# Another choice of squares on ScalarE, and the residual sum x + x1 stored from the key stage

## What was changed

ScalarE squares groups 1, 3 and 7 of a key step in place of 0, 2 and 7, and VectorE's squares and ScalarE's relu of group 0 move in their engines' order. x is loaded into its own two tiles; VectorE writes x1 beside it, GpSimd adds the two, and the sum is stored where x1 was stored. In the value stage the load of x and the add of x to x1 go away, and the remaining add comes after the product. One tile of f_w_value (number 2) is loaded later, when the last sigmoid(fr) is stored, and is used last.

```diff
-    ACT_SQ = (0, 2, 7)
+    ACT_SQ = (1, 3, 7)
     def c_x_load(e, k):
-        if k >= 3:
-            e.wait_ge(C_ap, k - 2)
-            e.wait_ge(C_so[k % 3], 16 * (k // 3))
-        e.dma_start(x1t[k % 3], x_h[...]).then_inc(C_x[k % 3], 16)
+        if k >= 2:
+            e.wait_ge(C_so[k % 2], 16 * (k // 2))
+        e.dma_start(xin[k % 2], x_h[...]).then_inc(C_x[k % 2], 16)
-    def c_x1_store(e, k):
-        ...
+    def c_xs_store(e, k):
+        e.wait_ge(C_xs, k + 1)
+        e.dma_start(xs_tm[128 * k:128 * k + 128, :], xin[k % 2]).then_inc(C_so[k % 2], 16)
+
+    def c_xs(e, k):
         e.wait_ge(C_x1, 2 * k + 2)
+        e.tensor_tensor(xin[k % 2], xin[k % 2], x1t[k % 2], ALU.add).then_inc(C_xs, 1)
     def c_gpsimd(e):
         ...
             if i < NC - 1:
+                c_xs(e, 2 * i + 2)
+                c_xs(e, 2 * i + 3)
                 c_factors(e, i + 1)
         ...
-                for j in range(3):
+                for j in range(2):
                     fwv_load(e, j)
         ...
+        for q in range(2):
+            e.wait_ge(C_ro[q], 16 * NC)
+        fwv_load(e, 2)
     def c_vector(e):
         ...
                 w_scan(e, v + 1)
+            c_relu2(e, i, 0)
+            if w:
                 w_ratio(e, v + 1)
                 w_y(e, v)
-            c_relu2(e, i, 1)
+            c_relu2(e, i, 2)
             if w:
                 w_scan(e, v + 2)
-            c_relu2(e, i, 3)
-            if w:
                 w_y(e, v + 1)
                 w_ratio(e, v + 2)
     def c_scalar(e):
         ...
                 c_sums(e, i + 1, 0)
             if w:
                 w_recip(e, v)
+            c_relu(e, i, 0)
             if more:
                 c_sums(e, i + 1, 1)
-            c_relu(e, i, 0)
             c_relu(e, i, 1)
             if more:
                 c_apply(e, i + 1, 0)
                 c_apply(e, i + 1, 1)
+                c_xs_store(e, 2 * i + 2)
+                c_xs_store(e, 2 * i + 3)
     def p_sync(e):
         ...
-            e.dma_start(sq[s], x1_tm[r, :]).then_inc(P_s[s], 16)
+            e.dma_start(sq[s], xs_tm[r, :]).then_inc(P_s[s], 16)
             e.dma_start(sfq[s], sfr_tm[r, :]).then_inc(P_r[s], 16)
-            if q >= 2:
-                e.wait_ge(P_to[s], 16 * (q // 2))
-                e.wait_ge(P_ev, q - 1)
-            e.dma_start(y1q[s], x_h[r, :]).then_inc(P_x[s], 16)
     def p_tensor(e):
         ...
-        for c in range(NP):
+        for k, c in enumerate(P_ORDER):      # (0, 1, 3, 4, 5, 6, 7, 2)
     def p_vector(e):
         ...
-            e.scalar_tensor_tensor(sq[s], sq[s], 1.0, y1q[s], ALU.mult, ALU.add).then_inc(P_v, 1)
```

More of the change, by code:

```diff
@@ L53, in build @@
     y_d = dram("y_d", [NA, 128, DC, 512], BF16)
-    x1_tm = dram("x1_tm", [T, D], F32)
+    xs_tm = dram("xs_tm", [T, D], F32)
     fk2_d = dram("fk2_d", [NC, 128, FC // 2, 2, 256], BF16)
@@ L58, in build @@
     y1_bf = dram("y1_bf", [T, D], BF16)
-    COLS = 52224
+    COLS = 52992
     sb = stack.enter_context(nc.sbuf_tensor("arena", [128, COLS], F32))
@@ L123, in build @@
     X0 = Y0 + 24576
-    assert X0 + 10776 == COLS
+    assert X0 + 11544 == COLS
     xn = f32v(X0, DC, 513)
@@ L129, in build @@
     dn2 = [f32v(X0 + 2056 + 256 * j, 256) for j in range(2)]
[L130 to L133, removed]
+    xin = [f32v(X0 + 2568 + 1024 * j, 1024) for j in range(2)]
+    x1t = [f32v(X0 + 4616 + 1024 * j, 1024) for j in range(2)]
+    rt2 = [f32v(X0 + 6664 + 1024 * j, 1024) for j in range(2)]
+    fst = [bf16v(X0 + 8712 + 512 * j, 2, 4, 128) for j in range(4)]
+    sfs = [bf16v(Z0 + 4672 + 512 * j, 1024) for j in range(2)]
     d2s, dvs, ers = stg[0:2], stg[2:4], stg[4:7]
@@ L152, in build @@
     W_nd, W_ln, W_y, W_o = sem("W_nd"), sem("W_ln"), sem("W_y"), sems("W_o", 2)
-    C_y, C_x, C_so = sems("C_y", 2), sems("C_x", 3), sems("C_so", 3)
+    C_y, C_x, C_so = sems("C_y", 2), sems("C_x", 2), sems("C_so", 2)
+    C_xs = sem("C_xs")
     C_wo, C_x1, C_st, C_pl, C_ap = (sem("C_" + n) for n in ("wo", "x1", "st", "pl", "ap"))
@@ L336, in c_first_loads @@
         c_x_load(e, 1)
-        c_x_load(e, 2)
     def a_gpsimd(e):
@@ L379, in a_gpsimd @@
         w_init(e, u)
+        c_xs(e, 0)
+        c_xs(e, 1)
         c_factors(e, 0)
@@ L649, in a_last_r @@
                 c_apply(e, 0, 1)
+                c_xs_store(e, 0)
+                c_xs_store(e, 1)
         w_recip(e, u + 2)
         w_recip(e, u + 3)
-    ACT_SQ = (0, 2, 7)
+    ACT_SQ = (1, 3, 7)
     def wait_square(e, n):
@@ L671, in c_x_load @@
     def c_x_load(e, k):
-        if k >= 3:
-            e.wait_ge(C_ap, k - 2)
-            e.wait_ge(C_so[k % 3], 16 * (k // 3))
-        e.dma_start(x1t[k % 3], x_h[128 * k:128 * k + 128, :]).then_inc(C_x[k % 3], 16)
+        if k >= 2:
+            e.wait_ge(C_so[k % 2], 16 * (k // 2))
+        e.dma_start(xin[k % 2], x_h[128 * k:128 * k + 128, :]).then_inc(C_x[k % 2], 16)
     def c_y_load(e, i):
@@ L681, in c_y_load @@
         e.dma_start(yc2[i % 2], y_d[i // 2, :, :, h:h + 256]).then_inc(C_y[i % 2], 16)
-    def c_x1_store(e, k):
+    def c_xs_store(e, k):
+        e.wait_ge(C_xs, k + 1)
+        e.dma_start(xs_tm[128 * k:128 * k + 128, :], xin[k % 2]).then_inc(C_so[k % 2], 16)
+    def c_xs(e, k):
         e.wait_ge(C_x1, 2 * k + 2)
-        e.dma_start(x1_tm[128 * k:128 * k + 128, :], x1t[k % 3]).then_inc(C_so[k % 3], 16)
+        e.tensor_tensor(xin[k % 2], xin[k % 2], x1t[k % 2], ALU.add).then_inc(C_xs, 1)
     def c_fk_store(e, i, g):
@@ L704, in c_sync @@
                 if i == 0:
+                    c_x_load(e, 2)
                     c_x_load(e, 3)
@@ L863, in c_x1 @@
             if oh == 0:
-                e.wait_ge(C_x[k % 3], 16 * (k // 3 + 1))
+                e.wait_ge(C_x[k % 2], 16 * (k // 2 + 1))
+                if k >= 2:
+                    e.wait_ge(C_ap, k - 1)
+                    e.wait_ge(C_xs, k - 1)
             e.wait_ge(C_wo, 4 * i + g + 1)
-            e.scalar_tensor_tensor(x1t[k % 3][:, o], out_bank(i, g // 2, oh), 1.0, x1t[k % 3][:, o], ALU.mult,
-                                   ALU.add).then_inc(C_x1, 1)
+            e.scalar_tensor_tensor(x1t[k % 2][:, o], out_bank(i, g // 2, oh), 1.0,
+                                   xin[k % 2][:, o], ALU.mult, ALU.add).then_inc(C_x1, 1)
     def c_relu2(e, i, g):
@@ L941, in c_sums @@
             e.wait_ge(C_pl, 7 * (i - 2) + 7)
-        ln_sums(e, st2[i % 2], q, x1t[k % 3], n2t[q], C_st, 2 * k)
-        c_x1_store(e, k)
+        ln_sums(e, st2[i % 2], q, x1t[k % 2], n2t[q], C_st, 2 * k)
     def c_apply(e, i, q):
@@ L948, in c_apply @@
         e.wait_ge(C_st, 2 * k + 2)
-        e.activation(n2t[q], x1t[k % 3], AF.Identity, bias=st[:, 12 + q:13 + q],
+        e.activation(n2t[q], x1t[k % 2], AF.Identity, bias=st[:, 12 + q:13 + q],
                      scale=st[:, 10 + q:11 + q]).then_inc(C_ap, 1)
@@ L1031, in build @@
     NP = 8
+    P_ORDER = (0, 1, 3, 4, 5, 6, 7, 2)
     P_w = sems("P_w", NP)
-    P_f, P_s, P_r, P_x = (sems("P_" + n, 2) for n in "fsrx")
+    P_f, P_s, P_r = (sems("P_" + n, 2) for n in "fsr")
     P_mm, P_v, P_pl, P_ap, P_ev = (sem("P_" + n) for n in ("mm", "v", "pl", "ap", "ev"))
@@ L1045, in p_fk_load @@
             e.wait_ge(C_ap, 2 * NC)
-            for s in range(3):
-                e.wait_ge(C_so[s], 16 * ((2 * NC + 2 - s) // 3))
+            for s in range(2):
+                e.wait_ge(C_so[s], 16 * NC)
         for j in range(4):
@@ L1054, in p_sync @@
             e.wait_ge(C_fo[j], 16 * 2 * NC)
-        e.wait_ge(C_ro[0], 16 * NC)
-        e.wait_ge(C_ro[1], 16 * NC)
         for q in range(NQ):
@@ L1061, in p_sync @@
             if q >= 2:
-                e.wait_ge(P_v, 6 * (q - 1))
-            e.dma_start(sq[s], x1_tm[r, :]).then_inc(P_s[s], 16)
+                e.wait_ge(P_v, 5 * (q - 1))
+            e.dma_start(sq[s], xs_tm[r, :]).then_inc(P_s[s], 16)
             e.dma_start(sfq[s], sfr_tm[r, :]).then_inc(P_r[s], 16)
-            if q >= 2:
-                e.wait_ge(P_to[s], 16 * (q // 2))
-                e.wait_ge(P_ev, q - 1)
-            e.dma_start(y1q[s], x_h[r, :]).then_inc(P_x[s], 16)
     def p_gpsimd(e):
@@ L1080, in p_gpsimd @@
                                 :, 2 * (j % 4):2 * (j % 4) + 2, :]).then_inc(G_w[p], 16)
-            e.wait_ge(P_v, 6 * q + 6)
+            e.wait_ge(P_v, 5 * q + 5)
             if q >= 2:
@@ L1090, in p_tensor @@
         wait_square(e, 8 * NC - 1)
-        for c in range(NP):
+        for k, c in enumerate(P_ORDER):
             e.wait_ge(P_w[c], 16)
             for q in range(2):
-                if c == 0:
+                if k == 0:
                     e.wait_ge(P_f[q], 16)
@@ L1098, in p_tensor @@
                         ins = e.matmul(bank[2 * q + oh], fkq[q][:, fc, :],
-                                       fwv_sb[:, fc, oh * 512:oh * 512 + 512], start=(fc == 0),
-                                       stop=(fc == FC - 1))
-                    if c == NP - 1:
```

(22 more changed lines are left out.)

## What the kernel has to compute

```python
xn  = layer_norm(x)                      # time mixing
k, v, r = mix(xn) @ w_key, mix(xn) @ w_value, mix(xn) @ w_recept
x1  = x + (wkv(k, v) * sigmoid(r)) @ w_output
xn2 = layer_norm(x1)                     # channel mixing
fk  = mix(xn2) @ f_w_key                 # 1024 -> 4096
fr  = mix(xn2) @ f_w_recept
ref = x1 + sigmoid(fr) * (square(relu(fk)) @ f_w_value)
y1  = layernorm(x + ref)                 # = layernorm(x + x1 + sigmoid(fr) * vk)
h   = silu(y1 @ wg.T) * (y1 @ wu.T)
out = layernorm(y1 + h @ wd.T)
```

## Where the time went without the edit

| | before |
|---|---|
| median of 3 runs | 2755.74 us (2755.7 to 2758.86) |
| the profiled execution | 2772.83 us, span 2771.3 us |
| TensorE (PE) busy | 2552.6 us, 92% |
| VectorE (DVE) busy | 1307.4 us, 47% |
| ScalarE (ACT) busy | 867.0 us, 31% |
| GpSimd (POOL) busy | 226.0 us, 8% |
| HBM read, written | 276.87 MB, 159.38 MB |
| DMA loads from x | 68, 512 KB each, 9.9 us to landing |

### One profiled run, no edit

How to read it: one execution, slowest core, us unless ns; L and a number is a source line. 1 busy time by engine, 2 the same in 40 slices (tenths; PEclk the granted TensorE clock), 3 DMA queues, 4 the chain that set the end, 5 groups by cost and what they waited for, 6 DMA issues and landing times.

```text
span 2771.3 us, 46674 instructions; the slowest of 8 cores (2742.6 to 2771.3 us)
## 1 busy us (share of the span) xinstructions
PE 2552.6 (92%) x16756; PEld 1674.8 (60%) x16896; DVE 1307.4 (47%) x1936; ACT 867.0 (31%) x1268; POOL 226.0 (8%) x633
## 2 busy tenths in 40 slices
PE   4689996599999999998999999999999999999998
PEld 2344442276767767775444444677777777777775
DVE  4488885478787878341434344322222222222222
ACT  5355651366666666552000000111111111111110
POOL 2011211111111111100000000000000000000000
PEclk8999998799999999999999999999999999999999
DMA  9956557855565655756898987811111111111110
GB/s 186 213 185 209 212 188 191 191 174 200 169 205 180 196 185 190 181 126 159 242 252 243 252 247 231 198 31 57 49 41 39 39 39 39 39 46 47 57 37 31
DMA packets 276597, 401.57 MB, mean 145 GB/s; under 512 B 51088, under 2 KB 153488, under 8 KB 276368
## 3 DMA queue, kind: packets, MB, share of 16 engines
q1 hardware_dynamic: 210384, 253.85, 29.6%
q0 software_dynamic: 25088, 46.14, 11.1%
q10 hardware_dynamic: 40896, 98.58, 10.1%
HBM read 276.87 MB, written 159.38 MB: 157 GB/s over the span
## 4 chain that ended last, share of the span: by engine, by line
PE 72%; DMA 13%; DVE 5%; issue 4%; ACT 4%; ACTq 1%; SPq 0%; DVEq 0%; POOL 0%; POOLq 0%
PE psum L1237 24%; PE psum L798 13%; PE psum L1251 12%; PE psum L1109 12%; DMA arena<-fk_d 4%; DMA w_d<-arena 4%; PE psum L815 4%; PE psum L837 2%; PE psum L460 2%; DMA arena<-w_d 2%; DMA arena<-x 1%; DMA fk_d<-arena 1%; PE psum L1098 1%; DVE arena L253 1%; DVE arena L475 1%
## 5 line engine op out<-in xcount | busy, mean ns | idle before, releaser
L1237 PE MATMUL psum<-arena 128*128 128x256 bf16 x6144 | 675.7, 273 | 4.1 <-DVE arena L1140 4.1
L1237 PEld LDWEIGHTS psum<-arena 128*128 128x128 bf16 x6144 | 602.3, 98 | 78.4 <-issue 4.5
L798 PE MATMUL psum<-arena 128*128 128x256 bf16 x4096 | 482.0, 280 | 37.1 <-ACT arena L972 35.1
L798 PEld LDWEIGHTS psum<-arena 128*128 128x128 bf16 x4096 | 409.9, 100 | 99.7 <-issue 40.6
L1109 PE MATMUL psum<-arena 128*128 128x512 bf16 x1882 | 422.4, 385 | 23.8 <-DMA arena<-fk_d 21.8
L460 PE MATMUL psum<-arena 128*128 128x512 bf16 x1501 | 348.0, 386 | 41.0 <-DVE arena L475 16.7
L1263 ACT ACTIVATE arena<-psum 128x512 bf16<-128x512 f32 x192 | 114.6, 597 | 842.6 <-PE psum L1237 842.6
L1269 DVE SCALAR_TENSOR_TENSOR arena<-psum,arena 128x512 bf16<-128x512 f32 x192 | 132.8, 692 | 506.7 <-PE psum L1237 506.7
L1109 PEld LDWEIGHTS psum<-arena 128*128 128x128 bf16 x1920 | 189.3, 99 | 256.9 <-issue 37.3
L1251 PE MATMUL psum<-arena 128*128 128x512 bf16 x1504 | 329.8, 379 | 1.7
L460 PEld LDWEIGHTS psum<-arena 128*128 128x128 bf16 x1536 | 151.0, 99 | 218.2 <-issue 55.4
(11 more groups left out here) (94 smaller groups left out, 1955.5 us busy)
## 6 DMA issues: line engine op xcount, KB each, us to landing
w_d<-arena SPq DMA_DIRECT2D x192, 256.0 KB, 2.8
arena<-w_d SPq DMA_DIRECT2D x64, 768.0 KB, 6.5
arena<-x SPq DMA_DIRECT2D x68, 512.0 KB, 9.9
fk_d<-arena ACTq DMA_DIRECT2D x128, 256.0 KB, 5.5
arena<-fk_d SPq DMA_DIRECT2D x32, 1024.0 KB, 10.4
x_tm<-arena ACTq DMA_DIRECT2D x32, 512.0 KB, 3.0
arena<-x_tm SPq DMA_DIRECT2D x32, 512.0 KB, 11.2
y_tm<-arena ACTq DMA_DIRECT2D x32, 512.0 KB, 6.9
```

The source lines that it names most:

```text
L798: ins = e.matmul(fkb[2 * (g % 2) + j // 2][:, :, j % 2, :], fwk_sb[g][:, kc, j * 128:j * 128 + 128], mk2[i % 2][:, kc, :], start=(kc == 0) ...
L1237: ins = e.matmul(bank[2 * (n % 2) + w][:, 256 * j:256 * j + 256], (wg_sb, wu_sb)[w][:, kc, hc * 128:hc * 128 + 128], yf[i % 2][:, kc, :], ...
```

## Expected

TensorE was taken to set the pace in both changed stages. Gains of 22 us in the key stage and 18 us in the value stage summed to 40 us, giving 2715 us, 2685 to 2743 in 8 of 10 cases.

## On the chip

Change in run time: +0.55%.

The kernel became slower: 2772.11 us median against 2758.16 us for the kernel before on the same chip, a ratio of 1.0055 (95% interval 1.0043 to 1.0068). The prediction was 2715 us. In some executions four or all of the eight cores show a lower granted clock and take longer; ratios leave these out, and a trace with four such cores is read on the other four.

A forecast was written before the change was run, and what follows sets the result against it.

The forecast's parts named there:

- The adds were counted as free: Key stage, GpSimd: its two adds fall where it is idle, so no cost was counted for them.
- moving group 0's square from ScalarE to VectorE: Key stage: VectorE's square ends near 886.8 instead of 888.9; about 1.7 us a step, 22 us over 13 steps.
- the pause of 2.4 us in front of group 2: Key step: TensorE stands about 2.4 us until ScalarE has squared group 0; the pause does not vanish.
- one of 1.5 us (forecast 1.3): Key step: group 2's square, behind later sums, normalisation and relu, comes about 1.3 us late for group 4.
- a loop of 45.6: Key step: VectorE and ScalarE loop from x1 through sums, relus and scan to next x1, some 45.6 us.
- the 13 pauses that were counted: Key stage: TensorE's wait for ScalarE's square of group 0 occurs 13 times, 35.1 us in all.
- What a pause costs behind itself: Key step: 64 matmuls behind the pause take 8.81 us, against 7.15 before it; about 4 us lost there.
- the lighter value stage: Value stage: one load in eight parts of the traffic goes, 512 KB a tile; gain 18 us.
- the pauses for fk2: Value stage: TensorE waits 21.8 us for fk2 in 8 pauses; 15 us of pauses counted as gain.
- The first pause for fk2: Value stage: this 6.3 us pause stays, since the third fk2 tile must still wait for a free buffer.
- The tile of f_w_value that is loaded late: Late f_w_value tile: has some 20 us to land and should cost nothing.
- one way to end slower: GpSimd's adds delay normalisation factors 2 us in 14 steps, value stage stays bound by fk2 loads: about 2775 us; slower 0.07.

## Afterwards

### Why the prediction was wrong

The main cause of the slowdown is that GpSimd's two full-width adds of a key step stop VectorE, in front of the work that TensorE waits for. The adds were counted as free, because GpSimd itself is idle there; that step of the prediction failed. Beside an add a product of 512 columns on VectorE took 2.67 us in place of 0.69 and a pair of scans 4.45 in place of 2.34, together 4.1 us a step. A step took 49.65 us in the changed kernel and 45.56 us in a kernel with the squares moved and no adds, which differ by 4.09 us; the means of ten steps, 49.5 and 45.7, differ by 3.8.

Four kernels bear this out. With the adds cut to two columns and all else as changed, the kernel took 0.985 of the time before; with the adds in full but made a little later, where VectorE is mostly idle anyway, 0.990; with the squares moved alone, 0.991; with the adds and the stored sum alone, 1.006. The changed kernel as it is took 1.0055. Where the adds ran in full beside VectorE's product and scans, the kernel was slower than before; in the other three it was faster.

Point by point:

- That moving group 0's square from ScalarE to VectorE saves about 22 us came out near. With that part alone the key stage went from 735.7 to 716.3 us, 19.4 us, though the two were traced on different chips; by the ratio, 0.991 of the time before on the same chip, it saved some 25 us (15 to 34). The form was right too: the pause of 2.4 us in front of group 2 shrinks to 0.2 to 1.0 us, and one of 1.5 us (forecast 1.3) appears in front of group 4. The sizes were in part luck. A step gained 2.0 us where 1.7 were counted, and the prediction's own figures, a step of 47.65 us and a loop of 45.6, make 2.05; but of the 13 pauses that were counted the first and the last stayed (6.4 and 2.1 us, 7.7 and 1.4 before). A step does take 45.6 us, the length forecast for the loop from x1 through sums, relus and scan to the next x1; that this loop sets it is not shown. What a pause costs behind itself was read rightly: the 64 matmuls behind it took 8.81 us before, at a granted clock of 0.80 of full speed (889.1 to 897.6), between its two levels of 1.2 and 2.4 GHz, and 8.4 to 9.9 us with the change, at 0.70 to 0.84 in the steps read; behind the short pauses with the squares alone they took 7.15 us, at 1.00, the upper level.
- That the lighter value stage gives 18 us was right in total: it gave 15.8 us with the whole change, and 16.8 us lie between two kernels on one chip, the squares alone (472.5 us) and the stored sum alone (455.7). The split was not: the pauses for fk2 gave 10.2 us where 15 were counted. The load that went was 15.7 of 107.2 MB, a seventh of the traffic and not an eighth. The first pause for fk2 stays (7.7 us on the slowest core), as forecast. The tile of f_w_value that is loaded late cost nothing: the first 128 value matmuls took 27.79 us in both kernels.
- That the two adds cost nothing was wrong, by 53 us: 769.3 us of key stage with the whole change, 716.3 with the squares alone on the other chip. The ratios, each to the kernel before on its own chip, point the same way: 1.0055 with the full adds and 0.9851 with adds of two columns lie some 56 us apart. Ten steps hold 38 us of it, and a part of the rest is the first pause, 11.7 us in place of 6.4. Gains of 19.4 and 15.8 us less 53.0 leave the profiled executions 17.8 us longer in these two stages; the timed runs differ by 14 us.
- The prediction named one way to end slower: adds that hold up the normalisation factors by 2 us in 14 steps, with a value stage that gives nothing back, for 2775 us. By its own terms that is 28 us on 2755.74, or 2784. The measured 2772.11 us came close for another reason. On GpSimd the adds did not stand in the factors' way: after the second add it waited 1.66 us for ScalarE's sums before the first factor. They delayed the step through VectorE, and by more than 2 us; and the value stage did give back.

How the two engines meet can be read from the ends. VectorE's product began at 887.83, when the first add had been issued at 886.68, and ended at 890.50; the add ended at 889.94, and the 0.56 us behind it is nearly the 0.69 us that the product takes alone. Of two scans beside the second add, the later ended 1.09 us behind it, and a scan alone takes 1.21. This is what waiting for the add's end gives, and not running beside it at a lower rate; the next two steps show the same lengths (2.67 us, and 4.44 and 4.45). The add waits likewise: the first was issued while a VectorE instruction with two inputs of 128 x 1024 ran, which ended at 887.72, and its own end came 2.22 us later. It took 3.20 us on average beside such work, 2.36 where none fell beside it. The Trainium skill states this in "SBUF — State Buffer", section "SBUF: two separate sides": the port pair that VectorE and GpSimd share is an exclusive lock, held for a whole instruction, and a VectorE instruction with two SBUF inputs needs it against a GpSimd instruction that reads SBUF. The trace agrees, with the ends above.

Not every VectorE instruction was stopped. With the adds made later, VectorE's square of group 2, which has one input in PSUM and one in SBUF, ran while the adds did and took 1.22 us, no longer than elsewhere. The same page, section "Who interferes with whom", says that a VectorE instruction with at most one SBUF input, outside its two-port modes, does not contend with GpSimd; the 1.22 us agree. ScalarE's relu of group 0 beside the second add took 1.01 us, its usual time.

What stays open: the kernel with adds of two columns still has a key stage of 720.9 us on the four cores read, 5 us above that of the squares moved alone, and the one with the adds made later 727.5 us, 11 us above; no run separates these rests. The whole change and the kernel with the squares alone were not traced on the same chip, so the 53 us carry what the two chips differ by.

### What to carry to other kernels

An idle engine is not free room if its work can stop an engine whose results the pace depends on. Before work that reads two tiles goes to GpSimd, look at what VectorE does in the same microseconds, and count its instructions with two inputs in SBUF there as delayed until GpSimd's ends: here 2.0 to 2.1 us for each add. The same work can be nearly free a few microseconds later, so look for a stretch where VectorE is idle too, such as the 5.26 us here in which it waits for ScalarE. When a change bundles a gain and a cost, a cut at points that every core has, stage by stage, shows at once which part went which way.

### What the runs showed of the hardware

- A GpSimd add of two 128 x 1024 f32 tiles took 2.36 us on average where no two-input instruction of VectorE fell beside it, and 3.20 us beside VectorE's scans and products. In the steps read, VectorE's product lost 2.0 us to one such add and its pair of scans 2.1 us to the other.
- An add of 128 x 2 on GpSimd at the same place still took 0.93 us on average, and 0.20 us in a step where VectorE had stopped beforehand (1183.76, core 5). One that was issued at 823.98 ended at 825.08, right behind the VectorE instruction beside it (825.02). Yet VectorE's scan (1212 ns) and product (698 ns) kept their usual times.
